# Four graph layers on one core: paired loads in layer one, the target row in device memory, the self loop added by VectorE

### What is the reference?

```python
h = relu(layernorm(x))
# layer one: gated graph unit
agg = adj @ h; msg = relu(agg @ W_msg.T + b_msg); x = x + gru(msg, h)
# layer two: attention
H = h @ weight.T; C = a_src[None, :] + a_dst[:, None]
Tau = adj.T * exp(max(0.2 * C, C))
x = x + (adj.T * (Tau / Tau.sum(1, keepdims=True))) @ H
# layer three: graph convolution
A = adj + eye(N); d = (A.sum(1) + 1e-8) ** -0.5
x = x + relu((d[:, None] * A * d[None, :]) @ h @ W)
# layer four: hyperbolic aggregation with A_hat = adj
x = x + hyperbolic(h, adj, W)
```

### Which lines change?

Layer one loads two neighbouring tiles at a time, so that one run of a row is 4 KB, into three slots of two tiles (`pairs`), in two halves by row blocks. `dst_row` is gone: a group's row is written once to device memory and read back onto all partitions into `dst_t`. In layer three VectorE adds the identity to the diagonal tile in the ring, and the four products with `tmp` and ScalarE's copy into `tmp` are gone. The groups of layer one are written out, not looped, on SyncE, TensorE and ScalarE. Four entries of `GRU_AT` move by one step.

```diff
-        dst_row = sb("dst_row", [P, N])
+        with nc.sbuf_tensor("pairs", [P, PAIRS, B, 2 * C], F32) as pairs:
+            pass
+        spare = sb("spare", [P, 2 * B, C])
+        ring = sb("ring", [P, SLOTS, B, C])
...
-            "npre": (12, 13), "n": (14, 14), "mix": (15, 15), "mixed": (16, 16), "to_nodes": (19, 13), "x_new": (20, 19),
-            "keep_x": (21, 20), "stats": (21, 19), "norm": (24, 21), "hT": (27, 18), "h_t": (28, 24), "proj": (30, 21),
+            "npre": (12, 13), "n": (14, 14), "mix": (15, 15), "mixed": (16, 16), "to_nodes": (20, 13), "x_new": (21, 19),
+            "keep_x": (22, 20), "stats": (22, 19), "norm": (25, 21), "hT": (28, 18), "h_t": (28, 24), "proj": (30, 21),
...
+            def first_body(g, first):
+
+                for m in range(TILES // 2):
+                    n = g * (TILES // 2) + m
+                    rows = adj[g * C:(g + 1) * C, 2 * m * C:(2 * m + 2) * C].rearrange("(b p) c -> p b c", p=P)
+                    landed = pair_in[n % PAIRS]
+                    if n == 0:
+                        for c in range(2):
+                            sp.dma_start(pair(n)[:, :, c * C:(c + 1) * C], rows[:, :, c * C:(c + 1) * C]).then_inc(first_in[c], 16)
+                    elif n < PAIRS:
+                        for c in range(0, B, 2):
+                            sp.dma_start(pair(n)[:, c:c + 2, :], rows[:, c:c + 2, :]).then_inc(landed, 16)
+                    else:
+                        at, k = divmod(2 * (n - PAIRS), TILES)
+                        store(at, k, 0)
+                        store(at, k, 1)
+                        store(at, k + 1, 0)
+                        sp.wait_ge(hi_ready, (n - PAIRS + 1) * 2 * B)
+                        sp.dma_start(pair(n)[:, 0:2, :], rows[:, 0:2, :]).then_inc(landed, 16)
+                        store(at, k + 1, 1)
+                        sp.dma_start(pair(n)[:, 2:4, :], rows[:, 2:4, :]).then_inc(landed, 16)
+                    if n < 2:
+                        for b in range(3 if n else 1, GROUPS if n else 3):
+                            load_x(b)
...
-                    if p == L2 and k == 2:
-
-                        pe.wait_ge(self_ready, g + 1)
-                        for b in range(B):
-                            nc.tensor.matmul(acc[:, b * P:(b + 1) * P], tmp[:, b, :], ident[:, :], start=False, stop=False)
...
-                    nc.scalar.activation(dst_row[:, bass.ds(e * C, C)], e1[:, :], ACT.Exp, scale=0.8).then_inc(exps_ready, 1)
+                    if e > 0:
+                        act.wait_ge(dst_kept, 16 * e)
+                    nc.scalar.activation(dst_out[:, :], e1[0:1, :], ACT.Exp, scale=0.8).then_inc(exps_ready, 1)
+                    act.wait_ge(exps_ready, 3 * e + 3)
+                    act.dma_start(kept_dst[e:e + 1, :], dst_out[:, :]).then_inc(dst_kept, 16)
...
-                    if p == L2 and k == 0:
-                        nc.scalar.activation(tmp[:, :, :], grp(nat_b, g), ACT.Copy).then_inc(self_ready, 1)
...
+                    if p == L2 and k == g:
+                        act.wait_ge(self_added, g + 1)
...
+                            act.wait_ge(dst_kept, 16 * (g + 2))
+                            act.dma_start(dst_t[:, :], kept_dst[bass.ds(g + 1, 1), :].to_broadcast([P, C])).then_inc(dst_in, 16)
+                        if jb == 3 * B:
+                            act.wait_ge(dst_in, 16 * (g + 2))
+                            nc.scalar.activation(dst_early[:, :], dst_t[:, :], ACT.Copy).then_inc(dst_early_ready, 1)
...
+                    if p == L2 and k == max(g - 1, 0):
+
+                        tile_arrived(dve, p, g, g)
+                        for b in range(B):
+                            eye = ring[:, g % SLOTS, b, b * P:(b + 1) * P]
+                            last = nc.vector.tensor_tensor(eye, eye, ident[:, :], ALU.add)
+                        last.then_inc(self_added, 1)
```

More of the change, by code:

```diff
@@ L29, in adjacency_stack @@
     WBUFS, PBUFS, POOL_P = 16, 8, 2
+    PAIRS = 3
     L0, L1, L2, L3 = range(4)
@@ L75, in adjacency_stack @@
         q_all = sb("q_all", [P, BLOCKS])
-        ring = sb("ring", [P, SLOTS, B, C])
+        dst_t = sb("dst_t", [P, C])
+        dst_out = sb("dst_out", [1, C])
+        kept_dst = nc.dram_tensor("kept_dst", [GROUPS, C], F32, kind="Internal").ap()
         junk = sb("junk", [P, 2, C], mybir.dt.bfloat16)
@@ L95, in adjacency_stack @@
         y_nat = sb("y_nat", [P, B, D])
-        tmp = sb("tmp", [P, B, D])
         den_s = sb("den_s", [P, C])
@@ L159, in due @@
         def due(step, e, jb):
-            return jb == GRU_AT[step][isinstance(e, int)]
+            return jb == GRU_AT[step][isinstance(e, int) and e == GROUPS - 1]
         def nodes(ps):
@@ L201, in adjacency_stack @@
         dst_ready, dst_early_ready = sem("dst_ready"), sem("dst_early_ready")
+        dst_kept, dst_in = sem("dst_kept"), sem("dst_in")
+        first_in = [sem("first_tile_in"), sem("second_tile_in")]
+        pair_in = [sem(f"pair_in{i}") for i in range(PAIRS)]
         w_made, p_made, pool_p_made, att_mm = sem("w_made"), sem("p_made"), sem("pool_p_made"), sem("att_mm")
@@ L223, in adjacency_stack @@
         den_ps_ready, rden_ready, z_nat = sem("den_ps_ready"), sem("rden_ready"), sem("z_nat")
-        self_ready = sem("self_ready")
+        self_added = sem("self_added")
         gcn_ps, gcn_scaled = sem("gcn_ps"), sem("gcn_scaled")
@@ L235, in adjacency_stack, with pair, pair_loads, passes @@
         block = ctx.enter_context(nc.Block())
-        def passes(engine, body, apart=False):
+        def pair(n):
+            return pairs[:, (n + 2) % PAIRS, :, :]
+        def pair_loads(n):
+            return 32 * (n // PAIRS + (n % PAIRS > 0))
+        def passes(engine, body, apart=False, written_out=()):
             for p in (L0, L1):
                 body(p, 0, True)
+                if p in written_out:
+                    for g in range(1, GROUPS):
+                        body(p, g, False)
+                    continue
                 last = GROUPS - (apart and p == L1)
@@ L262, in store @@
                              t_out[:, k % 2, 2 * half:2 * half + 2, :]).then_inc(kept_out[2 * (k % 2) + half], 16)
+            def first_body(g, first):
[21 more added lines that the diff above has]
+                            load_x(b)
             def body(p, g, first):
+                if p == L0:
+                    first_body(g, first)
+                    return
                 for k in range(TILES):
                     s, wrap = k % SLOTS, k < SLOTS
-                    storing = p == L0 and not (first and wrap) or p == L1 and first and wrap
-                    at = (g, k - SLOTS) if k >= SLOTS else ((GROUPS if p == L1 else g) - 1, k + SLOTS)
+                    stored = (GROUPS - 1, TILES - 2 * PAIRS + k)
+                    storing = p == L1 and first and k < 2 * PAIRS
                     if storing:
-                        store(*at, 0)
+                        store(*stored, 0)
+                        if k % 2 == 0:
+                            store(*stored, 1)
                     q = p - 1 if first and wrap else p
@@ L274, in body @@
                     if q == L0:
-                        sp.wait_ge(hi_ready, done * B)
+                        sp.wait_ge(hi_ready, GROUPS * BLOCKS - (2 - k // 2) * 2 * B)
                     elif q in (L2, L3):
@@ L288, in body, with pair_arrived @@
                     else:
-                        row, col = (k, g) if p == L1 else (g, k)
-                        tile = adj[bass.ds(row * C, C), bass.ds(col * C, C)]
+                        tile = adj[bass.ds(k * C, C), bass.ds(g * C, C)]
                         sp.dma_start(ring[:, s, :, :], tile.rearrange("(b p) c -> p b c", p=P)).then_inc(adj_in[s], 16)
[L292 to L297, removed]
+                    if storing and k % 2:
+                        store(*stored, 1)
             sp.sem_inc(out_stored, 16)
             load_x(0)
-            passes(sp, body, apart=True)
+            passes(sp, body, apart=True, written_out=(L0,))
             sp.wait_ge(out_stored, 16 * (GROUPS + 1))
+        def pair_arrived(engine, g, k):
+            n = g * (TILES // 2) + k // 2
+            if n == 0:
+                engine.wait_ge(first_in[k], 16)
+            else:
+                engine.wait_ge(pair_in[n % PAIRS], pair_loads(n))
         def tile_arrived(engine, p, g, k):
-            engine.wait_ge(adj_in[k % SLOTS], 16 * ((p * GROUPS + g) * (TILES // SLOTS) + k // SLOTS + 1))
+            engine.wait_ge(adj_in[k % SLOTS], 16 * (((p - L1) * GROUPS + g) * (TILES // SLOTS) + k // SLOTS + 1))
         @block.tensor
@@ L404, in products @@
                 pe.wait_ge(lo_ready, g * BLOCKS + jb + 1)
-                if jb == 0 and not isinstance(g, int):
+                if jb == 0 and g > 0:
                     pe.wait_ge(acc_free, g)
@@ L433, in stored_body @@
                     tile_arrived(pe, p, g, k)
+                    if p == L2 and k == g:
```

(40 more changed lines are left out.)

### What did one profiled run look like?

The page is one execution under the profiler, slowest core; times in us unless marked ns, Lnnn a source line. Parts: engine busy times, 40 slices in busy tenths (PEclk is TensorE's granted clock), DMA queues, the critical chain, the costliest instruction groups (busy, mean ns, idle before and its releaser), DMA issues.

```text
span 1240.2 us, 19203 instructions
## 1 busy us (share of the span) xinstructions
PE 1179.3 (95%) x5452; PEld 712.7 (57%) x5452; DVE 875.8 (71%) x1686; ACT 774.9 (62%) x1668; POOL 459.9 (37%) x397
## 2 busy tenths in 40 slices
PE   5999999999999899999999999999998899999995
PEld 4777777777777333333333346666665556565653
DVE  5665656656656899888899845667766677777774
ACT  5866676667666655766656344556655667676763
POOL 4644445434445456555656731222222200000000
PEclk9999999999999999999999999999999899999998
DMA  9999999999999667667676658888888577777771
GB/s 323 316 355 340 347 335 351 345 353 347 339 352 339 225 201 241 223 210 237 210 229 216 224 203 305 294 306 304 305 293 290 177 248 261 261 254 265 258 268 51
DMA packets 115557, 341.06 MB, mean 275 GB/s; under 512 B 7728, under 2 KB 17200, under 8 KB 99120
## 3 DMA queue, kind: packets, MB, share of 16 engines
q1 hardware_dynamic: 108672, 337.67, 79.1%
q10 hardware_dynamic: 6832, 2.76, 0.8%
HBM read 271.19 MB, written 69.21 MB: 274 GB/s over the span
## 4 chain that ended last, share of the span: by engine, by line
PE 39%; issue 22%; ACT 1%; POOL 1%; DVE 1%; POOLq 1%; DMA 0%; DVEq 0%; ACTq 0%
PE acc_ps L482 17%; PE t_ps L435 8%; PE t_ps L490 5%; PE t_ps L459 2%; PE t_ps L460 2%; PE t_ps L464 2%; PE e L322 1%; PE t_ps L441 1%; PE e L383 1%; POOLq L1161 0%; ACT split_hi_t L706 0%; PE e L390 0%; DMA ring<-kept 0%; POOL sc L1194 0%; ACT junk L623 0%
## 5 line engine op out<-in xcount | busy, mean ns | idle before, releaser
L1041 DVE TENSOR_TENSOR split_lo_t<-ring,split_hi_t 128x1024 fp32r<-128x1024 f32 (+1 forms) x128 | 229.6, 1796 | 122.5 <-PE t_ps L464 95.0
L1092 DVE TENSOR_TENSOR t_lo<-t_ps,t_hi 128x512 fp32r<-128x512 f32 x256 | 171.9, 687 | 144.3 <-ACT t_hi L778 144.0
L706 ACT ACTIVATE split_hi_t<-ring 128x1024 fp32r<-128x1024 f32 (+1 forms) x128 | 190.1, 1486 | 126.7 <-DMA ring<-kept 126.4
L482 PE MATMUL acc_ps<-att_p,nat_a 128*128 128x512 f32 x512 | 239.2, 605 | 2.7 <-POOL att_p L1250 1.6
L1217 POOL TENSOR_TENSOR t_out<-t_hi,t_lo 128x512 f32<-128x512 f32 x128 | 166.8, 1305 | 198.3 <-DVE t_lo L1092 190.7
L1250 POOL TENSOR_TENSOR att_p<-att_w,ring 128x512 f32<-128x512 f32 x128 | 163.1, 1290 | 120.7 <-PE acc_ps L482 54.5
L482 PEld LDWEIGHTS acc_ps<-att_p,nat_a 128*128 128x128 f32 x512 | 91.2, 189 | 143.4 <-issue 111.1
L778 ACT ACTIVATE t_hi<-t_ps 128x512 fp32r<-128x512 f32 x256 | 149.1, 601 | 36.2 <-PE t_ps L519 33.7
L1083 DVE SCALAR_TENSOR_TENSOR att_w<-t_ps,exp_ms,ring 128x512 f32<-128x512 f32 x252 | 171.7, 739 | 0.0
L519 PE MATMUL t_ps<-ident,ring 128*128 128x128 f32 x1024 | 156.9, 278 | 7.8 <-DMA ring<-in_adj_dram 7.8
L519 PEld LDWEIGHTS t_ps<-ident,ring 128*128 128x128 f32 x1024 | 130.8, 144 | 43.7 <-issue 8.8
(11 more groups left out here) (175 smaller groups left out, 1704.7 us busy)
## 6 DMA issues: line engine op xcount, KB each, us to landing
ring<-in_adj_dram SPq DMA_DIRECT2D x128, 1024.0 KB, 6.2
ring<-kept SPq DMA_DIRECT2D x128, 1024.0 KB, 4.8
kept<-t_out SPq DMA_DIRECT2D x128, 512.0 KB, 8.0
x_all<-in_x_dram SPq DMA_DIRECT2D x8, 256.0 KB, 8.8
out_dram<-x_new ACTq DMA_DIRECT2D x8, 256.0 KB, 5.3
w_nat<-in_L_gnn_W_ih_dram ACTq DMA_DIRECT2D x1, 192.0 KB, 4.5
w_nat<-in_L_gnn_W_hh_dram ACTq DMA_DIRECT2D x1, 192.0 KB, 6.3
w_nat<-in_L_gnn_W_msg_dram ACTq DMA_DIRECT2D x1, 64.0 KB, 2.7
```

The lines of the kernel that those rows point to most:

```text
L482: nc.tensor.matmul(acc_ps[:, :], nat_a[:, jb, :], att_p[:, jb % PBUFS, :], start=jb == 0, stop=jb == BLOCKS - 1).then_inc(att_mm, 1)
L706: nc.scalar.activation(split_hi_t[:, k % 4, 0:SPLIT[p], :], ring[:, k % SLOTS, B - SPLIT[p]:B, :], ACT.Copy).then_inc(split_hi, 1)
L1041: nc.vector.tensor_tensor(split_lo_slot(p, k), ring[:, k % SLOTS, B - SPLIT[p]:B, :], split_hi_t[:, k % 4, 0:SPLIT[p], :].bitcast(F32), AL ...
L1092: nc.vector.tensor_tensor(t_lo[:, jb % LAG, :], t_ps[jb % LAG][:, :], t_hi[:, jb % LAG, :].bitcast(F32), ALU.subtract).then_inc(lo_ready, 1)
```

### How fast was the old version?

| what | before |
|---|---|
| median of three runs | 1245.48 us |
| the profiled execution | 1241.97 us, its span 1240.2 us |
| PE busy | 1179.3 us (95%) |
| DVE / ACT / POOL busy | 875.8 / 774.9 / 459.9 us |
| DMA in 80 to 400 us (layer one) | 99.6% of 16 engines, 110.21 MB in 42920 packets on the main queue |
| loads `ring<-in_adj_dram` there | 1024.0 KB each, median 8.6 us to landing |
| stores `kept<-t_out` there | 512.0 KB each, median 8.1 us to landing |
| ACT `t_out` waiting for stores there | 35.2 us in 22 waits, longest 3.6 us |

### What happened to the run time?

Change in run time: +1.2%.

The kernel became slower: 1259.69 us as the median of four runs (1253.65 to 1261.55), against 1243.71 us for the kernel before beside it (four runs). The ratio is 1.0124 with a 95% interval of 1.0095 to 1.0153. The profiled execution took 1261.04 us, with a span of 1259.2 us and a mean granted clock of TensorE of 0.977, against 0.992 before.

The account below looks back on a forecast made before the run. The prediction took TensorE to bound the kernel in both stages the change touches. Its terms, 6 + 8.5 - 2 = 12.5 us, came off 1245.5 us to give 1233 us, with a range of 1219 to 1247.

Parts of the forecast that it names:

- I give back 2 us: Layer three: VectorE's addition now stands ahead of the diagonal tile's split; 2 us taken off the gain.
- 8.5 us for four products per group: Layer three: the four products with the identity leave TensorE; over eight groups this gains 8.5 us.
- so I count nothing: First 40 us, fed by the DMA engines: more loads are queued ahead of the first stores; no gain counted.
- the 6 us for layer one: Layer one: moved transposes and quicker stores shorten TensorE's waits for the small chain, 6 us in all.
- Longer runs: Layer one: longer runs make transfers cheaper but shorten little by themselves.
- The transposes of the new state: Layer one: moving their place one step later takes most of TensorE's 5.5 us wait for the new state.
- One part of those 6 us: Layer one: quicker stores shorten ScalarE's 35.2 us of waits and with them part of the 8.1 us norm wait.
- The row through device memory: Layer two: the row is asked for many steps ahead and the work is kept; zero change.
- The other side: Stores queue behind 2 MB load bursts and written-out code needs fetching: about 1258 us; chance 0.14 for slower by over 0.5%.

### Why was the prediction wrong?

The forecast was 1233 us, in a range of 1219 to 1247; the changed kernel took 1259.69 us, outside the range, at a ratio of 1.0124 to the kernel before.

**The main cause: VectorE waits too early for the diagonal tile in layer three.** Layer three took 239.9 us instead of 226.4. Once per group VectorE adds the identity to the diagonal tile, one step ahead of the tile's use, and for that it has to wait until the tile is there, with its own later work behind it. With a ring of four slots the load of that tile is issued at the same event that lets VectorE do the split before it; the load takes 4.8 us, the split 1.23 us. VectorE idled 21.7 us in seven such waits, and behind it the small chain of the group came late, so TensorE, busy without a gap before, waited 11.8 us for it. With nothing but the addition moved behind the chain and the split of that step, the wait fell to 2.2 us, layer three to 221.1 us and the whole to 1242.28 us, level with the kernel before (1242.79 us beside these runs). With that wait alone put into the kernel before, with no addition, VectorE stood still for 22.4 us and the kernel took 1253.59 us. The Trainium skill states the same of the queue (PSUM — Partial Sum Buffer, section Engine vs sequencer instructions): the queues of ScalarE, VectorE and GpSimd are strict FIFO. The trace agrees: VectorE's next instructions of the group's chain started at 787.98 us, right behind an addition that had waited 3.49 us for its tile.

**The failed step: "I give back 2 us".** The prediction counted 8.5 us for four products per group that leave TensorE and 2 us for VectorE's addition, because VectorE had 15 us of idle time in every 40. The additions are indeed cheap (0.9 us a group). The wait ahead of them was never priced. The share of idle time says that an engine can take more work; it does not say that it may stand still at a given place. Nor does the addition stand ahead of the diagonal tile's own split, as the prediction had it, but a step earlier, ahead of the chain and the split of the tile before. What was needed was in the trace of before (700 to 965 us; the last row 730 to 945 us): TensorE's last product of a tile (L464) released both VectorE's splits, in 30 waits, and the loads from `kept`, in 66, and a load took 4.8 us.

```profile
DVE split_lo_t L1041 <- PE t_ps L464: 55.0, 30, 2.8
SPq L287 <- PE t_ps L464: 218.7, 66, 12.9
ring<-kept SPq DMA_DIRECT2D x61, 1024.0 KB, 4.8
```

**TensorE's clock added to it.** In layer three of the changed kernel, TensorE's granted clock was 0.96 on the mean and as low as 0.91 in a stretch of 40 us, each dip after one of these waits; before it was 1.00. Against the kernel with only the addition moved, which has the same instructions, TensorE was idle 10.8 us more in layer three (12.7 instead of 1.9) and busy 8.0 us more (227.2 instead of 219.2, at a granted clock of 0.96 instead of 1.00): 221.1 + 10.8 + 8.0 = 239.9 us. Of the 8.0 us, 5.8 are in the 128x512 products with the ring's tile, which took 126.2 us instead of 120.4. The Trainium skill says of the clock gate (TensorE: Matmul & The Clock Gate, section HAM oscillation — how this bites in real kernels) that waits inside a loop let the clock fall again and again, so that the work behind each wait starts cold; the trace agrees, with 0.83 from 790 to 800 us, right behind the wait of 3.13 us. It did not happen behind every wait: in the kernel before with the wait alone put in, the granted clock stayed at 1.00 behind waits of 2.25 and 2.35 us.

**A size that was off: the products.** Taking them off TensorE was forecast at 8.5 us. With the rest of the change kept, layer three took 226.4 us with them, and 221.1 us without them and with the addition in its better place: 5.3 us. Their own busy time was 8.4 us, but TensorE's in layer three fell only by 6.6 us (225.8 to 219.2): the products of the tiles' high parts became longer, 589 ns on the mean instead of 569, or 2.5 us, for a reason that no run shows. The other 1.3 us went into waits, 1.1 of them for the norm.

**A second failed step: "so I count nothing" for the start.** The first 40 us were seen to be fed by the transfers, and the later `x` was not followed. The parts 3 to 7 of `x` now stand behind two whole pairs, 4 MB, and parts 1 and 2 behind 2 MB instead of 1. VectorE's program takes the moments of `x` ahead of and between the splits of the first blocks, and its waits for `x` rose from 6.8 to 13.0 us; TensorE was busy 19.62 us of the first 40 instead of 23.65, with a granted clock of 0.79. Layer two began at 417.6 us instead of 411.6. With only these loads moved up again the kernel took 1252.07 us and layer two began at 409.2 us. That edit also lets the third pair be issued 4.8 us earlier; TensorE never waited for that pair in the changed kernel, so the waits for `x` are the likelier part, but no run takes the two apart. How much the late start costs varies with the clock: with the late order kept and a granted clock of 1.00 in the first 40 us, layer two began at 415.7 and 413.7 us in two other kernels. Of the four executions of the changed kernel, three had a mean clock of 0.977 to 0.980 and took 1258.34 to 1261.55 us; the fourth had 0.989 and took 1253.65 us.

**What was right, and what the 6 us for layer one came to.** Longer runs make the transfers cheaper without making layer one shorter: from 80 to 405 us the main queue moved the same 112 MB at 94.3% instead of 99.6% of the engines, in 30668 packets instead of 43576, and TensorE's pace in the middle of layer one was the same (213 matmuls from 200 to 240 us, both times). The transposes of the new state, moved by one step, did lose their wait of 5.5 us (the diff moves six entries of `GRU_AT`, not four). But of the 6 us forecast for layer one, at most some 2 us are to be seen with the start mended (409.2 against 411.6 us), and the same code of layer one gave 411.6 and 413.1 us in two kernels, so even that is near the scatter. Waits of TensorE for the low part of the transposed block, 8.3 us in the changed kernel and 7.1 with the start mended, came in. One part of those 6 us failed outright: the stores did not become quicker (a median of 8.5 us to landing instead of 8.1, from 80 to 400 us), and ScalarE's waits for them stayed (36.8 us instead of 35.2). The row through device memory cost nothing: layer two took 313.3 us against 313.4.

**The other side was named with the wrong reason.** The strongest way to slower was given as about 1258 us, close to the measured time, but by way of late stores behind bursts of loads and of fetching the written-out code. Late stores did appear, but not as the cost: GpSimd's waits for them rose from 6.4 to 31.4 us (80 to 400 us), and were still 22.5 us with the order of `x` mended, where layer one, bursts and written-out code included, was no longer than before. A number that comes out near the measurement does not make its mechanism true.

### What carries over to other kernels?

Before work is moved to an engine with idle time, ask at which event its new operand can exist, and at which event that engine gets to the place: if both hang on the same event and a transfer lies between, the engine stands still for the difference, with everything behind it. Put such a wait after the work that others wait for. When loads are merged, look again at what stands behind the first ones; small inputs needed early belong ahead of the second half of a large pair.

### What did the runs show that was not expected?

Short waits of TensorE can cost more than their length. Four waits of 11.8 us in total (3.13, 2.28, 3.07 and 3.39 us) came with another 8.0 us of longer work at a lower clock, where the same instructions with the addition moved ran at a granted clock of 1.00. In the kernel that had the wait but kept the products, the four waits in the same layer were shorter (the longest 2.35 us, 6.5 us in total) and the granted clock from 730 to 955 us stayed at 1.00. Length alone does not tell the two apart: in the changed kernel the clock was at 0.50 from 834 to 836 us, right behind the wait of 2.28 us.

Five loads of `x` of 256 KB each kept the issuing queue for 11.24 us in the changed kernel (8.16 to 19.4 us), behind 4.75 MB of loads issued in the first 8.2 us. The third pair was issued only after them, at 19.44 us; with the loads of `x` moved up it was issued at 14.68 us.
